# A diffusion block with experts: first modulations' weights on ScalarE's queue, experts' weights split at four places, new order in the first and last rounds

## The chip, the core and the metric

The kernel runs on one core of one Trainium2 chip. The metric is the device time of one execution in microseconds (us); the time of before is the median of three runs. The engines are TensorE (PE, with its weight loads PEld), VectorE (DVE), ScalarE (ACT), GpSimd (POOL) and SyncE (SP), which here only issues DMA transfers. Each engine runs its own instructions in the order in which they are written, and waits on semaphores for the others.

## What is computed

The block has 16 images of 256 tokens by 256 features, a condition vector `c` for each, and six modulation vectors made from it. Cut to what matters:

```python
mod = (silu(c) @ wmod).reshape(16, 6, 1, -1)
sa, ca, ga, sb, cb, gb = (mod[:, k] for k in range(6))
ga = sign(ga) * max(|ga|, 0.25);  gb = sign(gb) * max(|gb|, 0.25)
h = layernorm(x) * (1 + ca) + sa
q, k, v = h @ Wq, h @ Wk, h @ Wv            # 16 heads of 16; rotary on q and k
for each chunk of tokens:                   # decayed linear attention
    out = (q * q_decay) @ kv + ((q @ k.T) * dmask) @ v
    kv  = r_C * kv + (k * k_decay).T @ v
x = x + ga * (rms_norm(out, rms_w) @ Wo)
h = layernorm(x) * (1 + cb) + sb
base = h @ weight.T                         # weight: 256 x 256
w = top 2 of softmax(h @ router_w.T), renormalised, else 0      # 8 experts
experts = sum over e of w[e] * (h @ lora_A[e].T) @ lora_B[e].T * 2.0   # rank 16
x = x + gb * (base + experts)
```

## The kernel before

All weights and all 16 images (`X`) stay on chip. An image b goes through about forty steps, each a small function that waits for its inputs and issues one to some sixty instructions. Large products are done in three matmuls of rounded parts: a tensor is split into a high part (a rounded copy, `..._hi` or `...hi`) and a low part (the difference), and `mm3` adds hi by hi, hi by lo and lo by hi. The weights are split once, by VectorE, in `split_high` and `split_low` (lines 1307 and 1311): piece 1 is `wqkv`'s columns for q and k, piece 2 those for v, piece 3 `wo`, piece 4 `wbase`, piece 5 `wb` (the experts' second matrices). The activations are split for each image: ScalarE writes `hThi` (L817), GpSimd `hTlo` (L1139); likewise `h2Thi`, `h2Tlo`, and `aThi` with VectorE's `aTlo` (L1421).

The order of the work is written out by hand, engine by engine, as a list of calls. The first two images' steps are a list, then comes a loop (`for i in range(2, 13)`), in which a call such as `scores(i)`, `t4(i - 7)` or `lora_b(i - 9)` handles another image, then a list for the last rounds. In round i TensorE does `scores(i)`, `values(i + 1)`, `out_proj(i - 2)`, `t2(i + 1)`, `inter(i)`, `kv(i + 1)`, `pv(i, 0)`, `pv(i, 1)`, `project(i + 2, ...)`, `t1(i + 3)`, and of an image seven or eight behind `t4`, `f1`, `t5`, `base` and `lora_b`.

The steps that the prediction speaks of:

- `first_modulations` (TensorE): `silu(c)` (in `csilu`, from VectorE's `silu`) times the first third of `wmod`. It waits for `ident`, `c_silu` and `wmod1_loaded`. `gates` does the second third, `second_shifts` and `second_scales` the last.
- `stats1`, `mean1` (VectorE, L1320 and L1330), `moments1` (ScalarE), `spreads1` (GpSimd, L1096), `norm1` (ScalarE): the first layer norm. `t1` transposes it, `h_full` modulates it, `h_high` and `h_low` split it. `project` (q and k, halves t = 0 and 1) and `values` need `hTlo` and the split `wqkv`.
- `rot` (VectorE, L1362) and `rotate` (GpSimd): rotary. `t2` transposes q and k. `scores` is q by k, `mask` (VectorE, L1410) multiplies by `dmask` into `pT`, `pv` multiplies by the values, `inter` adds the state's part. `a_high`, `a_low` split the result, `out_proj` multiplies it by `wo`, `gate_attention` (VectorE, L1443) and `add_attention` (GpSimd) add it to `X`. `square_sum` (GpSimd, L1155), `sum_squares` (TensorE) and `mean_square` (VectorE, L1430) make its mean square.
- `t4`, `h2_full`, `h2_high`, `h2_low`: the second norm. `f1` (L344, `ps<-war`) gives the logits and the experts' first product. A chain of eleven small VectorE steps from `largest_logit` to `weigh` turns them into `z` (L1526). `t5` transposes `z`, `z_high` and `z_low` (L1537) split it, `base` and `lora_b` (L347) make the output, `gate_experts` (L1549) and `add_experts` (L1177) add it.

TensorE's results lie in eight banks of accumulator memory. `BANKS` gives the uses of each bank in turn, `take(use, b)` waits until the use before is freed. One bank serves `SC3` (a part of `scores`), then `O0` (attention's result); so `scores(i)` waits until `a_low(i - 1)` has read `O0`. `F1` of an image is free once its `z` is done, `F2` once its output is gated.

SyncE's queue carries the loads, in this order: `cT`, image 0, `wmod`'s first part, its second, image 1, `wqkv`, images 2 and 3, `wmod`'s last part, and so on; later also the spreading of the values (`vx<-v`, four transfers an image), the gates' way through memory (`store_gates`, then `attention_gate` and `experts_gate`) and the stores. ScalarE issues only `ident` and `small`.

## Time and profile of before

| what | us |
|---|---|
| median of three runs | 263.89 (263.78 to 263.92) |
| the profiled execution | 263.3 |
| its span, first to last instruction | 261.5 |
| TensorE busy in the span | 244.3 |
| VectorE, ScalarE, GpSimd busy | 202.4, 196.1, 178.8 |
| DMA: moved, mean rate | 21.43 MB, 82 GB/s |

The profile is taken of one execution. A row of the timeline gives a start, a duration, the engine and the line, what is written and read, and in brackets how long the engine was idle before it and what ended that. A group of instructions is printed as one row when it runs without a break. Matmuls overlap, so the start of the next is a better end than the duration.

### The profile page before, as it was taken

The page shows a single profiled execution, that of the slowest core. Times are in us where ns is not written, and L with a number is a line of the kernel's source. Part 1 is how long each engine was busy: PE and PEld are TensorE (multiplying, and loading weights), DVE is VectorE, ACT ScalarE, POOL GpSimd, SP SyncE. Part 2 cuts the span into 40 slices and gives each one's busy share as a digit, 9 for nine tenths or more (in the row PEclk, how much of TensorE's full clock was granted, in tenths as well). Part 3 has the DMA queues.
Part 4 walks back from the last instruction along what each step waited for, and adds up shares of the span by engine and source line. Part 5 has one row for each costly group of instructions (what it writes and reads, how often), then busy time and mean ns, then how long its engine had stood idle before and what let it go on. Part 6 is the DMA issues. An engine that isn't in the chain of part 4 may idle for free.

```text
span 261.5 us, 11466 instructions
## 1 busy us (share of the span) xinstructions
PE 244.3 (93%) x4392; PEld 218.9 (84%) x4392; DVE 202.4 (77%) x679; ACT 196.1 (75%) x482; POOL 178.8 (68%) x235
## 2 busy tenths in 40 slices
PE   0999798999798999999999999899999999999984
PEld 0778687889697888989898998789899999999973
DVE  2598686778797887989697896848597889798873
ACT  2559888788777889999789797868758785685740
POOL 4279445859476686969396776838476776997863
PEclk9999999999999999999999999999999999999999
DMA  6993303032221403112011040401321110324232
GB/s 188 392 336 80 108 8 90 26 93 48 62 73 33 100 18 112 45 45 60 6 44 40 20 107 3 122 7 60 104 73 55 58 47 18 119 74 140 63 117 85
DMA packets 25381, 21.43 MB, mean 82 GB/s; under 512 B 2528, under 2 KB 24160, under 8 KB 25328
## 3 DMA queue, kind: packets, MB, share of 16 engines
q1 hardware_dynamic: 25040, 20.51, 26.5%
q8 instruction: 35, 0.57, 0.9%
q10 hardware_dynamic: 288, 0.19, 0.2%
q14 instruction: 18, 0.15, 0.2%
HBM read 12.28 MB, written 4.23 MB: 63 GB/s over the span
## 4 chain that ended last, share of the span: by engine, by line
PE 80%; POOL 6%; issue 6%; DVE 4%; DMA 2%; ACT 1%; SPq 0%; DVEq 0%; POOLq 0%; ACTq 0%
PE ps L344 52%; PE ps L347 18%; PE ps L446 5%; PE ps L404 2%; PE ps L559 2%; DMA wmod<-in_wmod 2%; POOL h2Tlo L1148 2%; POOL rstd L1096 1%; POOL X L1177 1%; POOL X L1170 1%; PE ps L525 1%; POOL hTlo L1139 1%; DVE aTlo L1421 1%; DVE pT L1410 0%; DVE rotc L1362 0%
## 5 line engine op out<-in xcount | busy, mean ns | idle before, releaser
L1114 POOL TENSOR_TENSOR qk<-rotc,rots 128x256 f32<-128x256 f32 x32 | 23.7, 741 | 42.9 <-DVE rots L1365 42.9
L344 PE MATMUL ps<-wqkv_hi,hThi 128*128 128x512 f32 (+1 forms) x128 | 47.1, 368 | 0.2 <-POOL hTlo L1139 0.2
L344 PE MATMUL ps<-wqkv_lo,hThi 128*128 128x512 f32 (+1 forms) x128 | 43.2, 338 | 0.0
L344 PE MATMUL ps<-wqkv_hi,hTlo 128*128 128x512 f32 (+1 forms) x128 | 43.2, 338 | 0.0
L1410 DVE TENSOR_TENSOR pT<-ps,dmask 128x1024 f32<-128x1024 f32 x32 | 37.7, 1219 | 6.4 <-PE ps L344 6.4
L1096 POOL TENSOR_TENSOR rstd<-ve,half 128x2 f32<-128x2 f32 x32 | 23.1, 723 | 9.0 <-ACT neg L766 9.0
L344 PEld LDWEIGHTS ps<-wqkv_hi,hThi 128*128 128x128 f32 x128 | 24.1, 188 | 5.4 <-issue 2.4
L1362 DVE TENSOR_TENSOR rotc<-ps,small 128x256 f32<-128x256 f32 x32 | 13.5, 421 | 17.5 <-PE ps L344 17.4
L344 PEld LDWEIGHTS ps<-wqkv_hi,hTlo 128*128 128x128 f32 x128 | 24.1, 188 | 2.9
L1170 POOL TENSOR_TENSOR X<-X,up 128x512 f32<-128x512 f32 x16 | 20.6, 1286 | 7.1 <-DVE up L1443 7.1
L344 PEld LDWEIGHTS ps<-wqkv_lo,hThi 128*128 128x128 f32 x128 | 24.1, 188 | 1.6
L1177 POOL TENSOR_TENSOR X<-X,up 128x512 f32<-128x512 f32 x15 | 19.3, 1287 | 8.7 <-DVE up L1549 8.7
L845 ACT ACTIVATE qk<-ps 128x256 f32<-128x256 f32 x32 | 12.2, 382 | 14.9 <-DVE rots L1365 14.7
L1127 POOL TENSOR_TENSOR kd<-qk,small 64x256 f32<-64x256 f32 (+1 forms) x32 | 20.7, 650 | 2.6 <-ACT qk L845 0.4
L1139 POOL TENSOR_TENSOR hTlo<-hT,hThi 128x512 fp32r<-128x512 f32 x16 | 21.1, 1321 | 1.6 <-ACT hThi L817 1.6
L344 PEld LDWEIGHTS ps<-q_m,kT 32*64 32x64 f32 x1024 | 15.6, 130 | 7.2 <-issue 6.9
L344 PE MATMUL ps<-q_m,kT 32*64 32x128 f32 x1024 | 19.4, 278 | 2.3 <-DVE aTlo L1421 2.3
L1148 POOL TENSOR_TENSOR h2Tlo<-wmod,h2Thi 128x512 fp32r<-128x512 f32 x16 | 20.7, 1293 | 1.1 <-ACT h2Thi L836 1.1
L347 PE MATMUL ps<-pT,vx 128*32 128x64 f32 x1024 | 20.3, 230 | 1.1 <-issue 1.1
L881 ACT ACTIVATE q_m<-ps,small 128x512 f32<-128x512 f32 x32 | 20.2, 687 | 0.0
L347 PEld LDWEIGHTS ps<-pT,vx 128*32 128x32 f32 x1024 | 18.3, 151 | 1.5 <-issue 1.3
L347 PE MATMUL ps<-wbase_hi,h2Thi 128*128 128x256 f32 x64 | 19.1, 299 | 0.3 <-DVE up L1549 0.2
(115 smaller groups left out, 780.6 us busy)
## 6 DMA issues: line engine op xcount, KB each, us to landing
X<-in_x SPq DMA_DIRECT2D x16, 256.0 KB, 4.5
vx<-v SPq DMA_DIRECT2D x64, 64.0 KB, 2.1
out<-X SPq DMA_DIRECT2D x15, 256.0 KB, 2.3
gate_a<-gates_dram SPq DMA_DIRECT2D x16, 128.0 KB, 3.6
gate_b<-gates_dram SPq DMA_DIRECT2D x16, 128.0 KB, 3.0
wmod<-in_wmod SPq DMA_DIRECT2D x3, 512.0 KB, 6.1
wqkv<-in_wqkv SPq DMA_DIRECT2D x1, 768.0 KB, 7.5
dmask<-in_dmask SPq DMA_DIRECT2D x1, 512.0 KB, 9.1
```

Source lines behind the costliest of these rows:

```text
L344: return pe.matmul(out, lhsT, rhs, start=start, stop=stop)
L347: return pe.matmul(out, lhsT, rhs, start=start, stop=stop, skip_group_check=True)
L881: last = act.activation(q_m[b % 2][:, :, :, :, x, :].rearrange("p t n f q -> p t (n f) q"), q[:, :, 1].rearrange("p t (m q) -> p t m q", q ...
L1096: pool.tensor_tensor(rstd[p][:], ve[p][:], half[:], ALU.pow).then_inc(S[f"rstd{x}_done"], 1)
L1114: pool.tensor_tensor(qk[t][b % 2][:, :, :, 0:8].rearrange("p w h d -> p (w h) d"), rotc[t][:], rots[t][:], ALU.add).then_inc(S[f"rotadd{t} ...
L1127: pool.tensor_tensor(kd[b % 2][rows, t], qk[t][b % 2][rows, 1], kdecay[rows].unsqueeze(2).broadcast_to([rows.stop, H, D]), ALU.mult).then_ ...
L1139: pool.tensor_tensor(hT_s[b % 2][1][:], hT[b % 2][:], hT_s[b % 2][0][:].bitcast(F32), ALU.subtract).then_inc(S["hT_split"], 1)
L1148: pool.tensor_tensor(h2T_s[b % 2][1][:], h2T[b % 2], h2T_s[b % 2][0][:].bitcast(F32), ALU.subtract).then_inc(S["h2T_split"], 1)
L1170: pool.tensor_tensor(X[:, b], X[:, b], up[b % 2][:], ALU.add).then_inc(S["x1_done"], 1)
L1177: pool.tensor_tensor(X[:, b], X[:, b], up2[b % 2][:], ALU.add).then_inc(S["out_done"], 1)
L1362: dve.tensor_tensor(rotc[t][:], x[:, :, 0:8], rcos[:, t].unsqueeze(1).broadcast_to([P, 2 * H, 8]), ALU.mult)
L1410: dve.tensor_tensor(pT[t][:].rearrange("p f r n x q -> p (f r) (n x q)"), scores_ps[:, :, t * NH * 2 * C:(t + 1) * NH * 2 * C], dmask[:], ...
```

## The change

The change has three parts.

**Loads.** The first part of `wmod` is issued by ScalarE, as its first instruction and ahead of `ident`, and no longer by SyncE. On SyncE `wqkv` goes ahead of image 1.

**Weights' splits.** `wbase` (piece 4) is split high behind `a_low(1)` in round 2 and low behind `stats2` in the same round; `wb` (piece 5) high behind `largest_logit` in round 5 and low behind `first_two` in round 6. Before, both pieces stood at the end of rounds 3 and 4. `wo` (piece 3) is split between `mask(0, 1)` and `take_state(1)`.

**Order.** The lists for the first two images and for the last rounds are new on all five engines. The loop ends one round earlier, and round 12 is part of the last list.

The diff, cut to its core:

```diff
             load(0)
-            sp.dma_start(wmod[:, :, 0:2 * E], wmod_dram[:, :, 0:2 * E]).then_inc(S["wmod1_loaded"], 16)
             sp.dma_start(wmod[:, :, 2 * E:4 * E], wmod_dram[:, :, 2 * E:4 * E]).then_inc(S["wmodg_loaded"], 16)
+            sp.dma_start(wqkv[:], a["wqkv"].rearrange("(k p) n -> p k n", p=P)).then_inc(S["wqkv_loaded"], 16)
             load(1)
-            sp.dma_start(wqkv[:], a["wqkv"].rearrange("(k p) n -> p k n", p=P)).then_inc(S["wqkv_loaded"], 16)
...
+            store_gates()
             spread_values(0)
             load(8)
-            store_gates()
...
         @block.scalar
         def _(act):
+            act.dma_start(wmod[:, :, 0:2 * E], a["wmod"].rearrange("(k p) n -> p k n", p=P)[:, :, 0:2 * E]).then_inc(
+                S["wmod1_loaded"], 16)
             act.dma_start(ident[:], a["ident"]).then_inc(S["ident_loaded"], 16)
...
+            silu()
             stats1(0)
             mean1(0)
-            silu()
...
-            for i in range(2, 13):
+            for i in range(2, 12):
                 a_low(i - 1)
+                if i == 2:
+                    split_high(4, wbase[:], [w[:] for w in wbase_s], "w2_loaded", 16 * 4)
                 rot(i + 1, 1)
...
                 stats2(i - 3)
+                if i == 2:
+                    split_low(4, wbase[:], [w[:] for w in wbase_s])
                 gate_attention(i - 2)
...
                 largest_logit(i - 7)
+                if i == 5:
+                    split_high(5, wb[:], [w[:] for w in wb_s], "w2_loaded", 16 * 4)
...
                 first_two(i - 7)
+                if i == 6:
+                    split_low(5, wb[:], [w[:] for w in wb_s])
...
                 rot(i + 2, 0)
-                if i == 3:
-                    split_high(4, wbase[:], [w[:] for w in wbase_s], "w2_loaded", 16 * 4)
-                    split_low(4, wbase[:], [w[:] for w in wbase_s])
-                if i == 4:
-                    split_high(5, wb[:], [w[:] for w in wb_s], "w2_loaded", 16 * 4)
-                    split_low(5, wb[:], [w[:] for w in wb_s])
```

On GpSimd `square_sum(0)` moves from behind `h_low(3)` to ahead of `rotate(2, 1)`. On VectorE the first lines go from `stats1(0), mean1(0), silu, stats1(1), take_modulations(0), mean1(1), split_high(1), stats1(2), split_low(1)` to `silu, stats1(0), mean1(0), take_modulations(0), split_high(1), stats1(1), stats1(2), mean1(1), split_low(1)`.

Names of before and of after stand beside lines that differ by a few (L344 is now L347). Here is TensorE's first piece before (`csilu,wmod`: first modulations; `ident,xn`: `t1`; `wmod,csilu`: `gates`; then `project(0, 0)`):

```order
L344 MATMUL ps<-csilu,wmod 128x16 x8
L404 MATMUL ps<-ident,xn0 128x128 x4
L344 MATMUL ps<-wmod,csilu 16x256 x4
L404 MATMUL ps<-ident,xn1 128x128 x4
L344 MATMUL ps<-wqkv_hi,hThi0 128x512
```

And now:

```order
L347 MATMUL ps<-csilu,wmod 128x16 x8
L407 MATMUL ps<-ident,xn0 128x128 x4
L347 MATMUL ps<-wmod,csilu 16x256 x4
L347 MATMUL ps<-wqkv_hi,hThi0 128x512
L347 MATMUL ps<-wqkv_lo,hThi0 128x512
```

The weights' product, `t1(0)` and `gates` are as they were; `t1(1)` (`ident,xn1`) now stands behind both halves of `project(0, ...)`.

VectorE before, from the end of round 3 (`rot(5, 0)`: `rotc0`, `rots0`) into round 4 (`a_low(3)`: `aTlo1`, then `rot(5, 1)`):

```order
L1362 TENSOR_TENSOR rotc0<-ps,small 128x256
L1363 TENSOR_TENSOR rots0<-ps,small 128x32x4
L1365 TENSOR_TENSOR rots0<-ps,small 128x32x4
L1307 CAST wbase_hi<-wbase 128x512
L1311 TENSOR_TENSOR wbase_lo<-wbase,wbase_hi 128x512
L1421 TENSOR_TENSOR aTlo1<-ps,aThi1 128x512
L1362 TENSOR_TENSOR rotc1<-ps,small 128x256
```

VectorE in round 2 now, from `a_low(1)` to `gate_attention(0)` (`up0`):

```order
L1470 TENSOR_TENSOR aTlo1<-ps,aThi1 128x512
L1356 CAST wbase_hi<-wbase 128x512
L1411 TENSOR_TENSOR rotc1<-ps,small 128x256
L1412 TENSOR_TENSOR rots1<-ps,small 128x32x4
L1414 TENSOR_TENSOR rots1<-ps,small 128x32x4
L1459 TENSOR_TENSOR pT0<-ps,dmask 128x1024
L1459 TENSOR_TENSOR pT1<-ps,dmask 128x1024
L1360 TENSOR_TENSOR wbase_lo<-wbase,wbase_hi 128x512
L1492 SCALAR_TENSOR_TENSOR up0<-ps,rrms0,gate_a0 128x256 x2
```

The two pieces of `wbase` are one round earlier and no longer next to each other: the cast lies ahead of `rot(3, 1)`, the difference between the masks and the gated attention.

TensorE at the end before, from `lora_b(13)` (`wb_hi,zThi1`) on (`war`: `f1(15)`; `ident,z0`: `t5(14)`):

```order
L347 MATMUL ps<-wb_lo,zThi1 128x256
L347 MATMUL ps<-wb_hi,zTlo1 128x256
L344 MATMUL ps<-war,wmod 128x136 x4
L525 MATMUL ps<-ident,z0 128x128 x2
L347 MATMUL ps<-wbase_hi,h2Thi0 128x256
L347 MATMUL ps<-wbase_lo,h2Thi0 128x256
```

And now:

```order
L350 MATMUL ps<-wb_lo,zThi1 128x256
L350 MATMUL ps<-wb_hi,zTlo1 128x256
L528 MATMUL ps<-ident,z0 128x128 x2
L347 MATMUL ps<-war,wmod 128x136 x4
L350 MATMUL ps<-wbase_hi,h2Thi0 128x256
L350 MATMUL ps<-wbase_lo,h2Thi0 128x256
```

`f1(15)` and `t5(14)` have changed places.

## Rows read from the trace of the kernel before

**Rows 1.** The page: busy time by engine, and the group of `hTlo`.

```profile
PE 244.3 (93%) x4392; PEld 218.9 (84%) x4392; DVE 202.4 (77%) x679; ACT 196.1 (75%) x482; POOL 178.8 (68%) x235
...
L1139 POOL TENSOR_TENSOR hTlo<-hT,hThi 128x512 fp32r<-128x512 f32 x16 | 21.1, 1321 | 1.6 <-ACT hThi L817 1.6
```

**Rows 2.** TensorE's waits: waited for, us in total, times, longest.

```profile
PE ps L344 <- DMA wmod<-in_wmod: 6.4, 1, 6.4
PE ps L344 <- DVE aTlo L1421: 2.3, 2, 1.4
PE ps L347 <- issue: 1.1, 1, 1.1
```

**Rows 3.** Windows: stretch, its length, busy time by engine, PEclk, DMA share, GB/s.

```profile
0.00:4.14 4.14, 0.00 (x0) 0.00 (x0) 0.00 (x1) 1.51 (x2) 2.13 (x9) 1.00 0.48 117
0.00:6.42 6.42, 0.00 (x0) 0.03 (x1) 1.61 (x7) 1.91 (x4) 2.81 (x10) 1.00 0.67 184
6.42:10.80 4.38, 4.38 (x20) 4.10 (x20) 1.20 (x6) 1.39 (x4) 0.23 (x2) 1.00 1.06 395
200.00:257.91 57.91, 56.54 (x777) 53.52 (x775) 47.73 (x177) 37.79 (x97) 44.44 (x51) 1.00 0.24 73
```

**Rows 4.** DMA issues: `small`, count, size, us to landing.

```profile
small<-in_small ACTq DMA_DIRECT2D x1, 125.0 KB, 5.4
```

**Rows 5.** Timeline, first 15 us: start, us, engine, line, [idle before, releaser].

```profile
6.42 3.57 PE L344 MATMUL ps<-csilu,wmod 128*128 128x16 f32 x16 [6.42 <-DMA wmod<-in_wmod]
...
10.80 0.69 DVE L1307 CAST wqkv_hi<-wqkv 128x1024 fp32r<-128x1024 f32 x1 [0.33 <-DMA wqkv<-in_wqkv]
...
11.55 0.75 DVE L1320 BATCH_NORM_STATS2 stat<-X 128x6 f32<-128x256 f32 x2
...
12.22 1.21 DVE L1311 TENSOR_TENSOR wqkv_lo<-wqkv,wqkv_hi 128x1024 fp32r<-128x1024 f32 x1
...
12.78 1.78 POOL L1139 TENSOR_TENSOR hTlo<-hT,hThi 128x512 fp32r<-128x512 f32 x1 [0.46 <-ACT hThi L817]
...
13.83 0.63 PE L404 MATMUL ps<-ident,xn 128*128 128x128 f32 x4
...
14.62 0.50 PE L344 MATMUL ps<-wqkv_hi,hThi 128*128 128x512 f32 x1 [0.15 <-POOL hTlo L1139]
```

**Rows 6.** Timeline, first rounds: the gates' store, and TensorE's waits.

```profile
24.50 0.50 SPq L290 DMA_DIRECT2D gates_dram<-up  x1
...
30.88 0.58 PE L347 MATMUL ps<-qdT,state 64*64 64x64 f32 x24 [0.94 <-DVE pT L1410]
...
40.73 0.31 PE L344 MATMUL ps<-ones,wmod 128*32 128x1 f32 x16 [0.44 <-POOL wmod L1155]
...
41.31 0.58 PE L347 MATMUL ps<-qdT,state 64*64 64x64 f32 x24 [0.27 <-ACT vk L866]
```

**Rows 7.** Timeline, VectorE and TensorE, in rounds 2 to 4 and 7.

```profile
51.43 0.88 DVE L1443 SCALAR_TENSOR_TENSOR up<-ps,rrms,gate_a 128x256 f32<-128x256 f32 x2 [0.74 <-issue]
...
53.49 0.16 DVE L1430 TENSOR_SCALAR ms<-ps 128x2 f32<-128x2 f32 x1 [0.52 <-PE ps L344]
...
68.06 1.11 DVE L1311 TENSOR_TENSOR wbase_lo<-wbase,wbase_hi 128x512 fp32r<-128x512 f32 x1
...
69.10 0.68 DVE L1421 TENSOR_TENSOR aTlo<-ps,aThi 128x512 fp32r<-128x512 f32 x1
...
70.03 1.20 PE L344 MATMUL ps<-q_m,kT 32*64 32x128 f32 x64 [1.36 <-DVE aTlo L1421]
...
80.10 0.87 DVE L1311 TENSOR_TENSOR wb_lo<-wb,wb_hi 128x256 fp32r<-128x256 f32 x1
...
101.60 0.42 DVE L1362 TENSOR_TENSOR rotc<-ps,small 128x256 f32<-128x256 f32 x1 [0.75 <-PE ps L344]
```

**Rows 8.** Timeline, TensorE, the last images: `lora_b(13)` and `t5(15)`.

```profile
250.16 0.39 PE L347 MATMUL ps<-wb_hi,zThi 128*128 128x256 f32 x1 [0.48 <-DVE zTlo L1537]
...
254.94 0.41 PE L525 MATMUL ps<-ident,z 128*128 128x128 f32 x2 [0.50 <-DVE z L1526]
```

More of the change, by code:

```diff
@@ L305, in _ @@
                 store(i - 10)
+            store(2)
+            experts_gate(5)
             store(3)
+            spread_values(12)
+            attention_gate(11)
+            spread_values(13)
             attention_gate(12)
-            spread_values(13)
             store(4)
@@ L624, in _ @@
             project(1, 1)
+            scores(0)
             t1(2)
-            scores(0)
             t2(1)
@@ L643, in _ @@
             project(3, 0)
+            project(3, 1)
             t1(4)
-            project(3, 1)
-            for i in range(2, 13):
+            for i in range(2, 12):
                 scores(i)
@@ L664, in _ @@
                 project(i + 2, 1)
+            lora_b(3)
+            scores(12)
+            t4(5)
+            values(13)
+            out_proj(10)
+            f1(5)
+            t5(4)
+            sum_squares(11)
+            t2(13)
+            project(14, 0)
+            inter(12)
+            kv(13)
+            pv(12, 0)
+            pv(12, 1)
+            project(14, 1)
+            base(4)
+            t1(15)
             lora_b(4)
+            t4(6)
             scores(13)
             values(14)
-            t4(6)
             out_proj(11)
+            t5(5)
             f1(6)
-            t5(5)
             t2(14)
@@ L679, in _ @@
             project(15, 0)
+            project(15, 1)
+            out_proj(12)
             base(5)
-            project(15, 1)
+            scores(14)
+            t4(7)
+            values(15)
             lora_b(5)
-            scores(14)
-            values(15)
-            t4(7)
-            out_proj(12)
+            f1(7)
             t5(6)
             t2(15)
-            f1(7)
+            inter(14)
             kv(15)
-            inter(14)
             sum_squares(13)
@@ L970, in _ @@
             norm1(5)
+            square(1)
             a_high(1)
-            square(1)
+            plain_dims(3, 0)
             moments1(6)
-            plain_dims(3, 0)
             h_full(4)
             h_high(4)
-            for i in range(2, 13):
+            for i in range(2, 12):
                 plain_dims(i + 1, 1)
@@ L1195, in _ @@
             h_low(2)
+            spreads1(5)
             rotate(2, 0)
             decayed_keys(2, 0)
+            square_sum(0)
             rotate(2, 1)
             h_low(3)
-            square_sum(0)
             decayed_keys(2, 1)
-            spreads1(5)
-            for i in range(2, 13):
+            for i in range(2, 12):
                 root_mean_square(i - 2)
@@ L1216, in _ @@
                 h2_low(i - 7)
+            root_mean_square(10)
+            add_experts(2)
+            square_sum(11)
+            spreads2(7)
             add_experts(3)
+            rotate(13, 1)
+            rotate(13, 0)
+            decayed_keys(13, 0)
+            h_low(14)
+            decayed_keys(13, 1)
+            add_attention(10)
+            spreads2(8)
+            root_mean_square(11)
+            rotate(14, 1)
+            add_experts(4)
             rotate(14, 0)
+            h2_low(5)
+            decayed_keys(14, 1)
             square_sum(12)
-            add_experts(4)
-            rotate(14, 1)
-            decayed_keys(14, 1)
-            root_mean_square(11)
             decayed_keys(14, 0)
@@ L1565, in _ @@
             rot(0, 0)
+            split_low(2, wqkv[:, :, v_columns], [w[:, :, v_columns] for w in wqkv_s])
             mean1(3)
@@ L1621, in _ @@
                 rot(i + 2, 0)
-                if i == 3:
-                    split_high(4, wbase[:], [w[:] for w in wbase_s], "w2_loaded", 16 * 4)
-                    split_low(4, wbase[:], [w[:] for w in wbase_s])
-                if i == 4:
-                    split_high(5, wb[:], [w[:] for w in wb_s], "w2_loaded", 16 * 4)
-                    split_low(5, wb[:], [w[:] for w in wb_s])
-            a_low(12)
+            a_low(11)
+            rot(13, 1)
+            gate_experts(3)
+            mask(12, 0)
@@ new lines, in _ @@
+            mask(12, 1)
+            gate_attention(10)
+            largest_logit(5)
+            mean_square(11)
+            z_low(4)
+            logits_less_max(5)
+            logit_differences(5)
+            experts_ahead(5)
+            expert_ranks(5)
+            rot(14, 0)
+            first_two(5)
+            sum_of_two(5)
+            decayed_queries(13)
+            take_state(13)
+            a_low(12)
+            one_over_sum(5)
+            expert_weights(5)
+            rot(14, 1)
@@ L1775, in _ @@
             gate_experts(13)
+            z_low(14)
             largest_logit(15)
```

349 lines of the change are left out of this document (182 added, 167 removed).

## The prediction

> **What bounds the kernel now.** I read the page first. TensorE is busy 244.3 us of a span of 261.5 us, VectorE 202.4, ScalarE 196.1, GpSimd 178.8 [rows 1]. So the span is TensorE's work plus 17.2 us in which it has none, and this change adds and removes no TensorE work: both kernels issue the same matmuls. What it can win is part of the 17.2 us; what it can lose is new idle time. The clock is no term, since every stretch shows a granted clock of 1.00, which is the 2.4 GHz level [rows 3].
>
> The second view is what TensorE waited for [rows 2]: 6.4 us until the first modulations' weights land, 2.3 us for `aTlo` in two waits, and 1.1 us in one pause that nothing in the trace explains. The timeline adds 0.94 us for a mask (`pT`) [rows 6] and half a microsecond each for `zTlo` and `z` near the end [rows 8]. About 3.6 us more lie behind the last matmul (it ends at 257.9), where the last image is gated, added and stored; the change leaves that piece as it is. The rest is short waits in the first rounds. The timeline is the third view, read at each of these places.
>
> **Start: the weights on ScalarE's queue.** In the trace of before the first matmul starts at 6.42 us, when `wmod`'s first part is there [rows 2, 5]. It was SyncE's third transfer, behind `cT` (16 KB) and an image (256 KB). It will be issued some 1 us earlier, beside them. The transfers share bandwidth: 117 GB/s over the first 4.14 us and 184 over the first 6.42 are 0.48 and 1.18 MB [rows 3]. If the new queue is served first, weights, `ident` and `cT` (0.59 MB) are in at about 4.6 us: 0.48 MB by 4.14, then 0.11 MB at the 0.70 MB per 2.28 us between the two rows. If both queues get half, 576 KB are through when twice that has moved, at 6.3 us, and nothing is won. `small`, the transfer that ScalarE's queue already had while the other was full, took 5.4 us for 125 KB [rows 4], so "served first" isn't safe. I take 5.2 us. `silu` now goes ahead of the statistics, so that `csilu` doesn't become the wait. Two things are late next: `ident` now sits behind the weights on the same queue, and TensorE waits for it first (some 0.2 us, in the 5.2).
>
> The Trainium skill (DMA: Bandwidth & Descriptors, section "Issuing engines are not separate DMA queues") says that transfers issued by different engines run on the same 16 DMA engines and interleave, so a second issuer saves only issue time. Of the issue times the trace shows `small`'s low share, which agrees. By that rule alone TensorE would start at about 6.3 us; that is a rival below.
>
> How much of 1.2 us survives? The work behind it is `first_modulations`, `t1(0)`, `gates`, then `project(0, 0)` at 14.62 [rows 5]. With the start 1.2 earlier, `gates` ends near 12.6. But `project` waits for the split of `wqkv`. That transfer landed at 10.80 [rows 5] and now has 256 KB less ahead: at 395 GB/s [rows 3] 0.65 us, so 10.15. Behind it VectorE does `split_high` 0.69, statistics of images 1 and 2 at 0.75 each, `split_low` 1.21 [rows 5], and a small mean between them (0.2, an estimate): 13.8 us. `hTlo` ran 1.78 us to 14.56 [rows 5]; its chain starts about 1.2 earlier, so 13.3. Hence `project(0, 0)` at about 13.9, 0.7 earlier. TensorE then idles between `gates` and `project`, and `t1(1)` (0.6 [rows 5]), which was hidden ahead of `project`, is behind it now. Net by `values(1)`: 0.1 to 0.2. **The early transfer alone is worth little.**
>
> **First rounds.** `scores(0)` now precedes `t1(2)`, so its masks start 0.45 us sooner; TensorE waited 0.94 for them before `inter(0)` at 30.88 [rows 6]. Gain 0.5. `square_sum(0)` goes ahead of `rotate(2, 1)` and `h_low(3)` on GpSimd, which ends the 0.44 at `sum_squares(0)`. The 0.27 behind it, `inter(1)` waiting for `vk`, stays or grows to 0.7, because TensorE comes there earlier [rows 6]. `split(3)` of `wo` moves to where VectorE waited. I count 0.5 for the rest, so **start and first rounds together 1.2 us**. Ends: all these waits gone and the start unhindered, 2.0; or a longer wait for `split_low`, since it and `hTlo` slow each other (`hTlo` took 1.78 us there, against a mean of 1.32; [rows 1, 5]), -0.2. `store_gates` moves ahead of `spread_values(0)` on SyncE and holds it until the gates are in memory. Before, that store was issued at 24.50, behind the values' transfers [rows 6]; if it is issued no later now, the values follow at 25 to 27.5 and land by 29.5, and `pv(0, 0)` comes behind `inter(0)`, near 31. That cover is some 1.5 us; if it is gone TensorE waits for the difference.
>
> **Experts' weights.** In rounds 3 and 4 both halves of a split stood between `rot` and `a_low`. `wbase_lo` begins at 68.06 and takes 1.11 us; `aTlo` then begins at 69.10 and ends at 69.78, and `scores(4)` starts at 70.03, 1.36 us late, so TensorE was free at 68.67 [rows 7]. With `wb_lo` (0.87) it is the same one round later; the two make the 2.3 of [rows 2]. `scores` needs `aTlo` since it takes the bank that `aTlo` reads. Without `wbase_lo` alone `aTlo` would have ended at 68.67, and without its cast too some 0.4 before TensorE wanted it; so nothing else is late, as in the later rounds of the loop, where TensorE has no gap. At the new places the four pieces meet VectorE's own waits. In round 2 it waits 0.74 ahead of the gated attention and 0.52 ahead of `ms`: 1.26 against `wbase_lo`'s 1.11 [rows 7]. The cast `wbase_hi`, at most the 0.69 of `wqkv_hi`'s twice-as-large piece [rows 5], lies ahead of `rot(3, 1)`, whose projection is only just being computed then. `wb`'s two pieces (a shorter cast, and 0.87) lie in rounds 5 and 6; a later round has a wait of 0.75 ahead of `rotc` alone [rows 7], and what stands between is not on TensorE's path until `state` and `qdT`, a round later. `base(0)`, the first user, comes in round 8. **Gain 2.3 us**; ends 2.3 and 1.5, the latter if a piece pushes a mask or a gate late.
>
> **End.** From 200 to 257.91 us TensorE is busy 56.5 of 57.9 [rows 3], so 1.4 us is all that order can give there. The two visible pieces are 0.48 for `zTlo` and 0.50 for `z` [rows 8]. `z_low(13)` now stands ahead of image 14's routing on VectorE, and `t5(13)` ahead of `lora_b(12)`: the 0.48 should go. `f1(15)` goes behind `t5(14)`, which takes 0.2 us of cover from image 15's routing, while `z_low(14)` (0.3) leaves that routing: the 0.50 stays within 0.1. `pv(15, 1)` and `out_proj(15)` come earlier by one image's work, which keeps the last image's attention off the path. **Gain 0.5 us**; ends 1.4 and -1.2 (the nearest row for an order that misses is a wait of about 0.5 for `z`; two or three of these).
>
> The pause of 1.1 us I leave in. **Sum**: 1.2 + 2.3 + 0.5 = 4.0. Span 261.5 - 4.0 = 257.5. The profiled execution took 263.3 for its span of 261.5, so 259.3, and the median of before is 0.6 above that execution: **259.9 us**.
>
> **Rivals.**
> 1. *The first rounds give nothing.* `project(0, 0)` is held by `split_low`, and a later wait eats the masks' gain. For: the window between `gates` and `split_low`. Against: the mask wait has one clear cause. 261.1 us.
> 2. *The shared DMA engines.* Both queues get half, TensorE starts at 6.3 as before. `gates` ends at 13.7, `hTlo` near 14.2, so `project` starts at 14.3: 0.4 of the 1.2 is lost. 260.3 us. This is what the Trainium skill's section named above would make of it.
> 3. *The splits' waits only move.* VectorE's gaps in rounds 2, 5 and 6 are less than its pieces, GpSimd slows them beside it (`wbase_lo` took 1.11 for a half-size piece), and half of the 2.3 comes back. 261.0 us.
> 4. *Slower: VectorE's routing sets the end.* Each image's `f1` needs the bank that the image before holds until its `z`. If the new order costs each of the last ten images the 0.5 us that image 15's `t5` waits [rows 8], that is 5.0 in place of the 0.5 gained: 263.9 - 3.5 + 5.0 = 265.4 us. It decides from 0.35 us an image on. Against: VectorE is busy 47.7 of 57.9 us there [rows 3], so it has 1 us an image.
> 5. *The pause goes too*, since it is bound to nothing in the program: 258.8 us.
> 6. *The end's order misses by about 1.5*: 261.4 us.
>
> **How the numbers follow.** Forecast, 258.9 to 260.9, each term near its value: 0.52. First rounds nothing 0.12, shared engines 0.08, splits moved 0.08, end missed 0.06, pause gone 0.10, slower 0.04. The range 258.3 to 262.0 holds the forecast, the pause and the single misses; two misses at once, or the slower rival, lie outside. A measurement of this kernel tells about 0.2% (0.5 us) from no change. Slower by more than that has 0.04, within it 0.03 (several misses at once), faster 0.93.
>
> **What the profile would show.** Right: a first matmul at about 5.2 us, `project(0, 0)` near 13.9, no wait of TensorE for `aTlo` in rounds 3 and 4, TensorE idle for some 13 us in all, `wbase_lo` behind the masks of round 2. Wrong: TensorE waiting for `wqkv_lo` past 14.5, for `vx` in round 0, a wait for `pT` or `state` in rounds 3 to 7, or several waits for `z`, `h2Tlo` or `up` after 200 us.

## The result and the profile after

The changed kernel takes 262.02 us (median of seven runs, 261.21 to 262.5), the kernel before took 263.78 beside it. The ratio is 0.9936, with a 95% interval of 0.9919 to 0.9954: faster by 1.8 us, where 4.0 were forecast. The profiled execution took 262.02 us for a span of 260.2, against 263.3 and 261.5, so 1.28 us of the gain can be followed in the traces. The page of after, busy time of each engine, and what TensorE waited for (in total, times, longest), which answer to [rows 1, 2]:

```profile
PE 245.9 (95%) x4392; PEld 218.8 (84%) x4392; DVE 202.7 (78%) x679; ACT 195.2 (75%) x482; POOL 178.8 (69%) x235
```

```profile
PE ps L347 <- DMA ident<-in_ident: 6.0, 1, 6.0
PE ps L350 <- issue: 0.9, 1, 0.9
PE ps L350 <- ACT vk L888: 0.7, 1, 0.7
PE ps L350 <- DVE pT L1459: 0.7, 1, 0.7
PE ps L347 <- issue: 0.6, 1, 0.6
PE ps L528 <- DVE z L1575: 0.5, 1, 0.5
PE ps L350 <- DVE up L1598: 0.4, 2, 0.2
PE ps L350 <- DVE qdT L1427: 0.3, 1, 0.3
```

The 2.3 us for `aTlo` are gone and the wait for `zTlo` too. New are a wait for `ident` in place of `wmod`, 0.6 with no releaser named, 0.3 for `qdT`, a second one for `up`, and `vk` grew from 0.27 to 0.7.

**Where the time went.** The two kernels issue the same matmuls, so one place of TensorE's work can be compared in both timelines: the start of a group of matmuls in before, less its start in after, is the lead there. I use five places: the first matmul of `out_proj(0)` (49.76 us in before), `sum_squares` of images 1, 4 and 10 (53.11, 87.83, 166.60; the group `ps<-ones,wmod` x16, one an image), and the last row (257.63). Between places the lead changes only by what happens there.

| stretch, by before's time | forecast | lead gained in after |
|---|---|---|
| start and first two images, to 49.76 | 1.2 | 0.47 |
| round 2, to 53.11 | 0 | -0.82 |
| rounds 3 and 4, to 87.83 | 2.3 | 2.38 |
| the loop on, to 166.60 | 0 | -0.03 |
| the pause at 167 (1.13, now 0.86) | 0 | 0.27 |
| the last lists, to 257.63 | 0.5 | -0.99 |
| sum | 4.0 | 1.28 |

One term was right to 0.1 us. One loss stood nowhere in the forecast, one gain was less than half of what I gave it, and one term had the wrong sign. The timelines of after (start, duration, engine and line, what is written and read, idle before it and what ended that) show how. First the start, TensorE and VectorE, which answers to [rows 5]:

```profile
6.01 3.60 PE L347 MATMUL ps<-csilu,wmod 128*128 128x16 f32 x16 [6.01 <-DMA ident<-in_ident]
9.67 1.11 PE L407 MATMUL ps<-ident,xn 128*128 128x128 f32 x4
14.28 0.50 PE L347 MATMUL ps<-wqkv_hi,hThi 128*128 128x512 f32 x1
```

```profile
5.90 0.75 DVE L1369 BATCH_NORM_STATS2 stat<-X 128x6 f32<-128x256 f32 x2 [1.12 <-DMA X<-in_x]
9.85 0.68 DVE L1356 CAST wqkv_hi<-wqkv 128x1024 fp32r<-128x1024 f32 x1
```

And the DMA issues of the first 16 us of after (KB each, median us from issue to landing):

```profile
wmod<-in_wmod ACTq DMA_DIRECT2D x1, 512.0 KB, 4.2
ident<-in_ident ACTq DMA_DIRECT2D x1, 64.0 KB, 4.7
cT<-in_cT SPq DMA_DIRECT2D x1, 16.0 KB, 3.0
```

`wmod` landed at 4.9 us, close to the 5.2 forecast. But `ident`, behind it on the same queue, landed at 5.9, and image 0, beside it on the other queue, at 5.9 too (it was 4.14). So the first matmul came at 6.01, and `project(0, 0)` at 14.28 in place of 14.62.

Round 2 of after, VectorE and TensorE:

```profile
50.15 1.81 DVE L1360 TENSOR_TENSOR wbase_lo<-wbase,wbase_hi 128x512 fp32r<-128x512 f32 x1
51.88 0.86 DVE L1492 SCALAR_TENSOR_TENSOR up<-ps,rrms,gate_a 128x256 f32<-128x256 f32 x2
```

```profile
52.85 0.69 PE L347 MATMUL ps<-vk,kd 64*64 64x64 f32 x24 [0.59 <-issue]
```

`wbase_lo` took 1.81 us, where [rows 7] had 1.11. GpSimd's row beside it:

```profile
50.12 1.28 POOL L1177 TENSOR_TENSOR hTlo<-hT,hThi 128x512 fp32r<-128x512 f32 x1
```

`gate_attention(0)` (`up`, L1492) stands behind it. Of accumulator bank 0 `BANKS` says `WO`, then `KV1`: `kv(3)` (`ps<-vk,kd`) may not write before `gate_attention(0)` has read `out_proj(0)`. It began 0.11 us behind its end. TensorE was idle for 0.59 us, and from `inter(2)` (`ps<-qdT,state`, at 51.68) to `kv(3)` it took 1.17 us in place of before's 0.40.

The end of after, TensorE:

```profile
210.80 0.36 PE L350 MATMUL ps<-wbase_hi,h2Thi 128*128 128x256 f32 x1 [0.30 <-DVE qdT L1427]
243.51 0.36 PE L350 MATMUL ps<-wbase_hi,h2Thi 128*128 128x256 f32 x1 [0.18 <-DVE up L1598]
253.66 0.41 PE L528 MATMUL ps<-ident,z 128*128 128x128 f32 x2 [0.51 <-DVE z L1575]
254.25 0.36 PE L350 MATMUL ps<-wbase_hi,h2Thi 128*128 128x256 f32 x1 [0.19 <-DVE up L1598]
```

`zTlo`'s 0.48 is gone and `z`'s 0.5 has stayed, both as forecast. New are a wait for `qdT(15)` (it frees the bank that `base(6)` takes) and a second one for `up` (before had one of 0.19).

### The profile page after: what moved, and what is told of

Same layout as the page of the kernel before. It is cut to its first block, busy times and chain, and to the rows that moved or that the text cites. A ratio compares the mean times of both kernels' runs of the same rounds, so it can differ in the third digit from the quotient of the medians.

```text
span 260.2 us, 11466 instructions
## 1 busy us (share of the span) xinstructions
PE 245.9 (95%) x4392; PEld 218.8 (84%) x4392; DVE 202.7 (78%) x679; ACT 195.2 (75%) x482; POOL 178.8 (69%) x235
## 4 chain that ended last, share of the span: by engine, by line
PE 89%; DVE 3%; ACT 2%; issue 2%; DMA 2%; POOL 1%; SPq 0%; DVEq 0%; ACTq 0%; POOLq 0%
PE ps L347 55%; PE ps L350 22%; PE ps L449 5%; PE ps L562 3%; PE ps L407 3%; DMA X<-in_x 2%; PE ps L528 1%; POOL hTlo L1177 1%; DVE up L1598 1%; DVE pT L1459 0%; ACT q_m L903 0%; ACT xn L805 0%; ACT hT L817 0%; DVE stat L1369 0%; DVE X L1871 0%
## 5 line engine op out<-in xcount | busy, mean ns | idle before, releaser
L347 PE MATMUL ps<-wqkv_hi,hThi 128*128 128x512 f32 (+1 forms) x128 | 47.2, 369 | 0.2
L347 PE MATMUL ps<-wqkv_lo,hThi 128*128 128x512 f32 (+1 forms) x128 | 43.3, 338 | 0.0
L347 PE MATMUL ps<-wqkv_hi,hTlo 128*128 128x512 f32 (+1 forms) x128 | 43.2, 338 | 0.0
L347 PEld LDWEIGHTS ps<-wqkv_hi,hThi 128*128 128x128 f32 x128 | 24.0, 188 | 5.9 <-issue 2.3
L347 PEld LDWEIGHTS ps<-wqkv_hi,hTlo 128*128 128x128 f32 x128 | 24.1, 188 | 2.9
L347 PEld LDWEIGHTS ps<-wqkv_lo,hThi 128*128 128x128 f32 x128 | 24.1, 188 | 1.6
L1165 POOL TENSOR_TENSOR kd<-qk,small 128x256 f32<-128x256 f32 (+1 forms) x32 | 19.8, 621 | 2.3 <-POOL qk L1152 0.5
L347 PEld LDWEIGHTS ps<-q_m,kT 32*64 32x64 f32 x1024 | 15.6, 130 | 5.1 <-issue 4.5
L347 PE MATMUL ps<-q_m,kT 32*64 32x128 f32 x1024 | 19.7, 278 | 0.1
```

The source lines that it names most:

```text
L347: return pe.matmul(out, lhsT, rhs, start=start, stop=stop)
L1165: pool.tensor_tensor(kd[b % 2][rows, t], qk[t][b % 2][rows, 1], kdecay[rows].unsqueeze(2).broadcast_to([rows.stop, H, D]), ALU.mult).then_ ...
```

## The experiments

Fifteen kernels. Times are medians with their own kernel before beside them (263.70 to 263.86). Five parts of the change can be put in or left out by themselves: the loads, the first lists, the splits, the last lists, and, as a new variant, "gate": `wbase`'s low split behind `gate_attention(0)`. The leads are against the trace of before, as above.

| kernel | parts | us | ratio, 95% | lead at 49.76 | 53.11 | 87.83 | 166.60 | end |
|---|---|---|---|---|---|---|---|---|
| after | all four | 262.02 | 0.9919 to 0.9954 | 0.47 | -0.35 | 2.03 | 2.00 | 1.28 |
| e1 | splits | 261.66 | 0.9883 to 0.9940 | -0.47 | -0.92 | 1.50 | 1.46 | 1.24 |
| e2 | loads | 265.12 | 1.0032 to 1.0077 | -1.24 | -1.24 | -1.35 | -1.39 | -0.29 |
| e3 | first | 264.00 | 0.9992 to 1.0044 | -0.37 | -0.37 | -0.49 | -0.51 | -0.76 |
| e4 | last | 264.03 | 0.9988 to 1.0024 | -0.23 | -0.23 | -0.27 | -0.32 | -0.85 |
| e5 | loads, first | 263.17 | 0.9966 to 1.0006 | 0.38 | 0.38 | 0.24 | 0.20 | 1.31 |
| e6 | loads, first, splits | 261.58 | 0.9905 to 0.9953 | 0.24 | -0.54 | 1.89 | 1.88 | |
| e7 | e6 with gate | 261.49 | 0.9893 to 0.9938 | 0.17 | 0.14 | 2.53 | 2.48 | 2.49 |
| e8 | after, `ident` first | 262.04 | 0.9920 to 0.9958 | -0.22 | -1.02 | 1.35 | 1.34 | 1.92 |
| e9 | e7, SyncE waits for `cT` | 261.55 | 0.9888 to 0.9949 | -0.65 | -0.65 | 1.74 | 1.71 | 1.37 |
| e10 | e7, `values(2)` first | 260.84 | 0.9873 to 0.9934 | -0.54 | -0.55 | 1.76 | 1.78 | 2.95 |
| e11 | after with gate | 260.95 | 0.9882 to 0.9935 | 0.10 | 0.10 | 2.56 | 2.51 | 1.50 |
| e12 | e11, `out_proj(13)` first | 263.62 | 0.9986 to 1.0024 | -0.19 | -0.19 | 2.21 | 2.21 | -0.40 |
| e13 | splits with gate | 261.46 | 0.9878 to 0.9926 | -0.46 | -0.46 | 1.91 | 1.87 | 3.04 |
| e14 | e13 with last | 261.76 | 0.9906 to 0.9946 | -0.82 | -0.82 | 1.57 | 1.54 | 1.01 |
| e15 | e13 with first | 261.50 | 0.9884 to 0.9946 | -0.34 | -0.38 | 2.04 | 2.00 | 3.14 |

In the profiled execution of e6 the granted clock had a mean of 0.95 (of 2.4 GHz) from 166 to 200 us and 1.00 elsewhere, so its lead at the end is left out.

### The four parts alone: e1 to e4

e1 is the kernel before with the splits moved:

```diff
             a_low(i - 1)
+            if i == 2:
+                split_high(4, wbase[:], [w[:] for w in wbase_s], "w2_loaded", 16 * 4)
...
             stats2(i - 3)
+            if i == 2:
+                split_low(4, wbase[:], [w[:] for w in wbase_s])
             gate_attention(i - 2)
```

> The kernel before, and of the change only the split of wbase and wb at the four new places. The prediction's term: both aTlo waits of rounds 3 and 4 (1.36 and 0.98 us) go and nothing comes: 2.3 us, 261.5. Theory from the traces of before and after: wbase's low split stands ahead of gate_attention(0) and takes 1.1 to 1.8 us there; kv(3) needs the bank that gate_attention(0) reads, so about 0.6 comes back in round 2: 1.7 us, 262.1. Rival 3 (the waits only move to the bank and to lora_b): 0.7 us, 263.1.

e2 moves the loads alone:

```diff
-            sp.dma_start(wmod[:, :, 0:2 * E], wmod_dram[:, :, 0:2 * E]).then_inc(S["wmod1_loaded"], 16)
...
+            act.dma_start(wmod[:, :, 0:2 * E], a["wmod"].rearrange("(k p) n -> p k n", p=P)[:, :, 0:2 * E]).then_inc(
```

> The kernel before, and of the change only the loads: the first part of wmod as ScalarE's first transfer, wqkv ahead of image 1. The prediction's term for the start: first matmul at 5.2, project(0,0) 0.7 earlier: 263.1. Theory from the traces: ident, now behind wmod on the same queue, lands near 5.9, and image 0 lands 1.7 later than before and with it xn(0), so t1(0) stands where it stood (9.7 to 9.8): 0 to 0.3 us, 263.5 to 263.8.

e3 takes the five lists of the first two images, e4 those of the last rounds. One line of each:

```diff
+            silu()
             stats1(0)
             mean1(0)
-            silu()
```

```diff
-            for i in range(2, 13):
+            for i in range(2, 12):
```

> The kernel before, and of the change only the new lists of the first two images, with the old loads and the old places of the splits in the loop. The prediction gave the first rounds 0.5 for the masks and 0.5 for the rest, the start left out: up to 1.0, 262.8. Theory from the traces (scores(2) of after was 0.46 earlier than before, of which 0.1 to 0.3 stood before scores(0) already): 0.2 to 0.4, 263.4 to 263.6.

> The kernel before, and of the change only the new lists of the last rounds (round 12 to the end). The prediction's term: 0.5 faster, 263.3; its rival 6: nothing. Theory from the traces: after was 2.0 ahead at 163 us and 1.3 ahead at the end of its span, so the last lists lose 0.5 to 0.7: 264.3 to 264.5, slower than before.

Measured: -2.2, +1.3, +0.1 and +0.2 us. The splits alone give as much as the whole change. In e1's trace rounds 3 and 4 give 2.42 (from -0.92 to 1.50) and round 2 costs 0.45: net 1.97, between the prediction's 2.3 and the theory's 1.7.

The loads alone make the kernel slower. Here is e2's start, VectorE and TensorE:

```profile
5.94 0.75 DVE L1321 BATCH_NORM_STATS2 stat<-X 128x6 f32<-128x256 f32 x2 [5.94 <-DMA X<-in_x]
7.46 0.19 DVE L1284 TENSOR_TENSOR csilu<-cT,ctmp 128x32 f32<-128x32 f32 x1
```

```profile
7.76 3.56 PE L343 MATMUL ps<-csilu,wmod 128*128 128x16 f32 x16 [7.76 <-DVE csilu L1284]
```

With the old list VectorE waits for image 0 first and makes `csilu` after its statistics. Image 0 now lands at 5.9, so the first matmul waits until 7.76. Both theories missed this, since both read the start with `silu` already ahead. It is the new first list that makes the new loads bearable: e5, with both, is 0.6 faster than before and 1.95 faster than e2. The costs of the two alone (1.3 and 0.1) do not add.

e4's median does not tell it from before; its lead falls by 0.53 behind 166.60.

### The start: e5, e8, e9

> The kernel before with the loads and the new first lists, and with the old places of the splits and the old last lists. If loads and first lists belong together (silu ahead of stats1(0) takes image 0, now late, out of the first matmul's path): as far ahead as after was at the first out_proj, 0.5: 263.3. If their costs alone simply add (1.3 and 0.1 slower): 265.2. The prediction's terms for the start and the first rounds: 1.2, 262.6.

e5 came out as the theory said: 263.17, lead 0.38 at `out_proj(0)`; its interval, 0.9966 to 1.0006, just holds no change. How the start's time varies from one execution to the next has to be taken out before a single trace is read, though: with the old loads and lists (before, e1, e4, e13, e14) the lead there is 0, -0.47, -0.23, -0.46 and -0.82, so the trace of before was the best of five. With both new (after, e5, e6, e7, e11, e12) it is 0.47, 0.38, 0.24, 0.17, 0.10 and -0.19. The means are -0.40 and 0.20: **by the traces the start and the first rounds are worth 0.6 us**, half of the 1.2 forecast. The medians do not confirm it. Three pairs of kernels differ in loads and first lists alone: e5 is 0.6 faster than before, but e6 (261.58) is only 0.1 faster than e1 (261.66), and e7 (261.49) is no faster than e13 (261.46). With the new lists and the old loads (e3, e15) it is -0.37 and -0.34, no gain at all. e3's TensorE shows what is missing there:

```profile
6.00 3.57 PE L344 MATMUL ps<-csilu,wmod 128*128 128x16 f32 x16 [6.00 <-DMA wmod<-in_wmod]
14.85 0.48 PE L344 MATMUL ps<-wqkv_hi,hThi 128*128 128x512 f32 x1 [1.18 <-DVE wqkv_lo L1311]
```

It has `wmod` on SyncE's queue, and its first matmul starts at 6.00, as in after. What it lacks is `wqkv` ahead of image 1: `project(0, 0)` waits 1.18 for `wqkv_lo`. Here a race shows. With the old loads `wqkv_lo` can begin only at 12.2 to 13.1, near GpSimd's `hTlo`. Where `wqkv_lo` is first (before 12.22, e1 12.38, e14 12.30) it takes 1.21 us. Where `hTlo` is first (e3, e4, e13, e15) it takes 1.75 to 2.23, and TensorE waits 0.81 to 1.18 for it. With the new loads and lists it begins at 11.9 to 12.6, always first, and takes 1.19 or 1.20. So of the two loads that were moved it is the order of `wqkv` and image 1 that seems to pay, and not the second queue. That is argued from the traces: no kernel moves one load alone.

Two kernels ask why. e8 is after with two lines exchanged, e9 adds a wait:

```diff
-            act.dma_start(wmod[:, :, 0:2 * E], a["wmod"].rearrange("(k p) n -> p k n", p=P)[:, :, 0:2 * E]).then_inc(
-                S["wmod1_loaded"], 16)
             act.dma_start(ident[:], a["ident"]).then_inc(S["ident_loaded"], 16)
+            act.dma_start(wmod[:, :, 0:2 * E], a["wmod"].rearrange("(k p) n -> p k n", p=P)[:, :, 0:2 * E]).then_inc(
+                S["wmod1_loaded"], 16)
```

> After with ident ahead of wmod's first part on ScalarE's queue. If the late ident is what holds the start back (first matmul at 6.0 where the prediction had 5.2): first matmul near 5.2 and 0.7 to 0.9 faster, 261.2. If image 0 holds it (it lands at 5.9, beside wmod, and xn(0) ends at 9.6 whatever the first matmul does): t1(0) stands at 9.6 to 9.7 again and the time is that of after, within 0.2.

```diff
             load(0)
+            sp.wait_ge(S["c_loaded"], 16)
             sp.dma_start(wmod[:, :, 2 * E:4 * E], wmod_dram[:, :, 2 * E:4 * E]).then_inc(S["wmodg_loaded"], 16)
```

> The kernel of e7_no_last_gate, and SyncE waits for cT's landing (at 3.0) between issuing image 0 and wmod's second part. If the transfers share one bandwidth (rival 2), image 0 and wmod's first part have it to themselves for longer: image 0 lands 0.5 to 1.2 earlier than 5.9, t1(0) starts near 8.8 to 9.2, and wqkv lands later by up to the 2 us of the wait, past the 9.8 at which VectorE wants it, which takes some or all of it back: 0 to 0.5 faster than e7. If image 0 is late because wmod's first part alone holds it up, it lands at 5.9 again and wqkv's delay shows as a loss of 0.5 to 1.5.

In e8 `ident` lands after 2.2 us and `wmod` then becomes the late one. Its issues and its first matmul:

```profile
wmod<-in_wmod ACTq DMA_DIRECT2D x1, 512.0 KB, 4.9
ident<-in_ident ACTq DMA_DIRECT2D x1, 64.0 KB, 2.2
```

```profile
6.25 3.57 PE L347 MATMUL ps<-csilu,wmod 128*128 128x16 f32 x16 [6.25 <-DMA wmod<-in_wmod]
9.65 1.09 PE L407 MATMUL ps<-ident,xn 128*128 128x128 f32 x4
```

`t1(0)` starts at 9.65, where it stood in after, and the median is the same (262.04), as the second alternative had it, but not by its reason. Image 0 lands at 5.39 here (VectorE's first statistics start then), and `t1(0)` stands behind TensorE's own first matmul, which came no earlier than 6.25. Behind it `hTlo` took 2.17 us, and the lead at `out_proj(0)` is 0.69 below after's. e9 takes SyncE's later transfers away for a while, and image 0 still lands only at 5.87 (VectorE's first statistics start there), while VectorE waits 0.57 for `wqkv` and `hTlo` then holds TensorE 1.2 us. Its lead at `out_proj(0)` is 0.82 below e7's, as the second alternative had it; its median is e7's within 0.1. So what image 0 competes with is `wmod`'s first part, and not what comes behind: it lands at 5.9 to 6.4 beside `wmod`'s first part, at 5.39 with `ident` ahead of that part (e8), and at 4.1 to 4.9 where that part stands behind it (before, e1, e3, e4, e13, e14). `cT`, image 0, `ident` and `wmod`'s first part are 848 KB. The first matmul starts at 6.0 whether `wmod` stands on the one queue (e3 6.00, e4 6.04, e13 5.97) or on the other (after 6.01, e5 5.96, e6 6.00, e7 5.97, e10 6.03). Slower starts are there with either: 6.42 in before, 6.19 in e15, 6.39 and 6.70 in e1 and e14 (there it is `csilu`, behind image 0's statistics, that is late), 6.13 in e11 and 6.31 in e12. Only e9, where SyncE holds its later transfers back, is earlier, at 5.75. The Trainium skill (DMA: Bandwidth & Descriptors, section "Issuing engines are not separate DMA queues") says that transfers of different issuers run on the same 16 engines and interleave; the eight traces at 5.96 to 6.04 agree.

### Round 2 and the last lists: e6, e7, e10 to e15

e6 is after with the old last lists. e7 and e11 put the low split behind the gate:

```diff
-                if i == 2:
-                    split_low(4, wbase[:], [w[:] for w in wbase_s])
                 gate_attention(i - 2)
+                if i == 2:
+                    split_low(4, wbase[:], [w[:] for w in wbase_s])
```

> After with the old last lists (loads, first lists and splits of the change). If the new last lists cost 0.5 to 1.0, as the leads at the last matmul say: 261.0 to 261.5, faster than after. If they give 0.5, the prediction's term: 262.5.

> The kernel of e6_no_last with wbase's low split behind gate_attention(0) in round 2 in place of ahead of it. If what round 2 loses is kv(3)'s wait for the bank that gate_attention(0) reads: its wait of 0.59 goes and the kernel is 0.5 to 0.6 faster than e6. If the wait only moves behind another step of VectorE's (largest_logit has nothing to do in round 2; stats1(7), the means and take_state(3) are later by the split in both): the same as e6.

> After with wbase's low split behind gate_attention(0): what e7 is, but with the new last lists. Round 2 gives 0.6: 261.4. Against e7 it measures the last lists again: theory 0.4 to 1.0 slower than e7, rival (the prediction's term) 0.5 faster.

Round 2 of e7, VectorE and TensorE:

```profile
51.27 0.88 DVE L1444 SCALAR_TENSOR_TENSOR up<-ps,rrms,gate_a 128x256 f32<-128x256 f32 x2 [0.74 <-issue]
52.06 0.68 DVE L1312 TENSOR_TENSOR wbase_lo<-wbase,wbase_hi 128x512 fp32r<-128x512 f32 x1
```

```profile
52.37 0.66 PE L343 MATMUL ps<-vk,kd 64*64 64x64 f32 x24
```

The gated attention starts 0.6 earlier and `kv(3)` has no wait. Round 2 costs 0.82, 0.78 and 0.80 of lead in after, e6 and e8, 0.45 in e1, and 0.00 to 0.04 in the eight kernels with gate. e11 is 1.1 us faster than after by the medians, 0.25 more than round 2 can explain; e7 is only 0.1 faster than e6. The pause, below, shows why medians can differ so.

The same split takes 0.68 us here against 1.81. The lengths go by one rule. `hTlo` ends at 51.40 in after and the split at 51.96; in e1 51.97 and 52.52; in e6 51.59 and 52.14; and in before GpSimd's `qk` beside it ends at 68.63 and the split at 69.17. The split ends 0.54 to 0.56 us after GpSimd's instruction, whenever it began: it stands still until then. (`wb_lo`, half its size, ends 0.28 after GpSimd's `qk`, at 80.97 against 80.69 in before.) The Trainium skill (SBUF — State Buffer, section "SBUF: two separate sides") says that VectorE, reading two operands from SBUF, and GpSimd take their shared pair of ports for a whole instruction, and the other is fully blocked; these four rows agree. With the gate first the split begins at 52.06, behind `hTlo` (to 51.69) and ahead of `add_attention` (from 52.76). Beside GpSimd's short `rstd` (2 elements a partition, 51.66 to 52.35) it shows no loss, so the rule is read from the large instructions alone.

e12 tried to cover the new waits of the last lists:

```diff
             pv(14, 1)
+            out_proj(13)
             base(6)
             t4(8)
             scores(15)
-            out_proj(13)
```

> The kernel of e11_after_gate with TensorE's out_proj(13) ahead of base(6), t4(8) and scores(15). If the new last lists lose 0.3 at base(6), which waits for qdT(15) to free its bank, and about as much in scores(15), which waits for a_low(14): both waits are covered by out_proj(13), and the kernel is 0.3 to 0.6 faster than e11. If the waits are covered elsewhere anyway, or gate_attention(13), now earlier, pushes the masks of image 15 back: the same or slower.

It was 2.7 us slower than e11: the slower side of its expectation, but by another way. TensorE of e12:

```profile
211.54 0.39 PE L347 MATMUL ps<-wo_hi,aThi 128*128 128x256 f32 x1 [1.23 <-DVE raw L1448]
218.67 0.50 PE L347 MATMUL ps<-war,wmod 128*128 128x136 f32 x2 [0.78 <-DVE pT L1459]
```

`out_proj` takes bank 0, which `kv(15)` had just filled: it waits 1.23 until `take_state(15)` (`raw`) has read it, and `scores(15)` and its mask come 2.5 us later. The place of `out_proj(13)` behind `scores(15)` covers that read. This is the trap of round 2 again, from its other side.

e13 and e14 measure the last lists once more, without the new start, and e15 the first lists.

> The kernel before and the four split places, wbase's low split behind gate_attention(0); old loads, old first and last lists. The splits then give the whole of the two aTlo waits with nothing lost in round 2: 2.3 to 2.4, 261.4; against e1_splits 0.2 to 0.5 faster.

> The kernel of e13_splits_gate with the new last lists. By the leads of the traces (after, e4, e11): 0.5 to 1.0 slower than e13, 262.1, with new waits for qdT(15) of 0.3 and for up, and the lead at the last matmul below the one at 197 us. By the medians of e7 and e11: 0.5 faster, 260.9. If the last lists are worth nothing: the same within 0.2.

> The kernel of e13_splits_gate with the new first lists and the old loads. If the first lists alone carry the start's gain: 0.3 to 0.5 faster than e13 and equal to e7. If they need wqkv's earlier landing (e3_first waited 1.2 for wqkv_lo, with the old loads): 0.2 to 0.4 slower than e7, and no faster than e13.

e13 has the whole 2.37 of rounds 3 and 4 and no loss before (261.46). e15 (261.50) is no faster than it, as the second alternative said, but by the medians it is no slower than e7 either.

The last lists by medians: e4 against before +0.2, after against e6 +0.4, e11 against e7 -0.5, e14 against e13 +0.3. That is 0.1 on average and settles no sign. The traces do for the profiled executions, once the pause is taken out. It stands inside `pv(11, ...)`, behind the 51st of its 64 matmuls in every kernel, and its length differs: 1.13 in before, 0.86 in after, 1.14 in e7 and e11, 1.41 or 1.42 in e1, e3 and e6, 0.86 in e4, e12 and e14, 1.50 in e9, and no row at all in e2, e5, e8, e10, e13 and e15. TensorE of e1, and the same matmuls of e13 in one unbroken group:

```profile
167.80 0.47 PE L347 MATMUL ps<-pT,vx 128*32 128x64 f32 x13 [1.41 <-issue]
```

```profile
164.88 1.61 PE L347 MATMUL ps<-pT,vx 128*32 128x64 f32 x64
```

A kernel whose pause is shorter than before's 1.13 gains the difference there, so I take 1.13 less its own pause off the lead that it gains from 166.60 to the end. In the nine kernels with the old last lists what is left lies between -0.03 and 0.06 (e1: -0.22 + 0.28 = 0.06; e13: 1.17 - 1.13 = 0.04). With the new ones it is -0.99 in after, -0.80 in e4, -0.55 in e8, -1.00 in e11 and -0.80 in e14. **In these five executions the new last lists lose 0.55 to 1.0 us.** The medians, over more executions, show less, and the traces cannot tell why. What tells the five apart is `scores(15)`, TensorE's 64 matmuls, here of after, e11, e14 and e8:

```profile
212.82 1.69 PE L347 MATMUL ps<-q_m,kT 32*64 32x128 f32 x64
```

```profile
212.54 1.73 PE L347 MATMUL ps<-q_m,kT 32*64 32x128 f32 x64
```

```profile
213.30 1.46 PE L348 MATMUL ps<-q_m,kT 32*64 32x128 f32 x64
```

```profile
212.68 1.21 PE L347 MATMUL ps<-q_m,kT 32*64 32x128 f32 x64
```

The next group starts 1.62, 1.66, 1.39 and 1.14 us behind theirs (1.43 in e4). In all eleven traces with the old last lists it is 1.13 or 1.14. e8, the only one of the five without the pause at 167, is also the only one without this stretch (e12, with `out_proj(13)` moved, has the pause and not the stretch). So the new last lists lose 0.55 by their order and 0.25 to 0.52 more in a second place. Of the 0.55 the rows name little: e8 has 0.29 for `qdT`, 0.18 for `up` and about 0.1 ahead of `t5(14)`, and 0.48 for `zTlo` is gone. The rest, over 0.4, is in steps between calls that are too short for a row of their own.

e10 was a try to better e7: TensorE's `values(2)` ahead of `scores(1)`, so that `vk(2)` frees its bank in time.

```diff
-            scores(1)
             values(2)
+            scores(1)
```

> The kernel of e7_no_last_gate with TensorE's values(2) ahead of scores(1). inter(1) waits 0.70 for ScalarE's vk(2), which frees the bank. If that wait is a loss of its own: it goes, pv(1,0) follows the masks without one, and the kernel is 0.5 to 0.7 faster than e7 (lead at out_proj(0) 0.5 to 0.7 higher). If it only moves to the masks, which come 1.4 later: the same.

The wait for `vk` went and another came. TensorE of e10:

```profile
41.78 0.30 PE L343 MATMUL ps<-ones,wmod 128*32 128x1 f32 x16 [1.43 <-DVE pT L1411]
```

`sum_squares(0)` takes the bank that the mask reads, and the mask is later by `values(2)`. The lead at 49.76 is 0.7 below e7's, worse than either alternative. The median (260.84) is lower than e7's all the same, within the two intervals. e10's profiled execution was without the pause.

## Why the prediction was right or wrong

**Rounds 3 and 4** (2.3): right, with its reason. 2.38 in after, 2.42 in e1, 2.37 in e13. Nothing else was late there.

**Round 2** (0): the step that failed is "1.26 against `wbase_lo`'s 1.11". Of the 1.26 only the 0.74 lies ahead of the gated attention, where the piece was put; the 0.52 lies behind it. By the prediction's own rows 1.11 in a gap of 0.74 was 0.37 late. The prediction also took the duration from another place, and asked only whether VectorE had the time. It asked neither what the piece takes beside `hTlo` (1.81), nor who waits for `gate_attention(0)`, which stands behind it. The clause "what stands between is not on TensorE's path" was written of rounds 5 and 6; it is false for round 2, by the bank. Rival 3 had the gaps that are too small and the slowing by GpSimd, at 1.15 us, but not the bank; it was 0.8 (0.45 in e1), and e7, e11 and e13 take it back.

**Start and first rounds** (1.2): the mechanism was right in part, the size was double. `wmod` did land at 4.9. The failed step is "served first ... 5.2": what is needed for the first matmul and for `t1(0)` is four transfers, and their sum arrives at 6.0 by either queue. The prediction named `ident` behind `wmod` and gave it 0.2; it was 1.1. It did not see that image 0 pays for `wmod` (4.14 to 5.9). Rival 2, the shared engines, had `project(0, 0)` at 14.3 (it was 14.28) and 0.8 for the whole; the traces and e5 have 0.6, two other pairs of medians 0.1 and 0.0. That it comes from `wqkv` ahead of image 1 and from the masks (`scores(0)` before `t1(2)`; their wait fell from 0.94 to 0.67) is argued, not tried one by one. The wait for `vk` grew from 0.27 to 0.7, as written.

**Last lists** (0.5): wrong in sign, -0.99 in after. "The 0.48 should go" and "the 0.50 stays" both hold. The failed step is that the sum was made from the waits that would go, with no count of those that the new order brings: 0.30 for `qdT`, 0.18 for `up`, 0.13 ahead of `t5(14)`, smaller ones that no row names, and 0.48 in `scores(15)`. Rival 6 (-1.0 for the end, 261.4 in all) had the end's size; the range had no room for it together with round 2.

**The pause** (0): 0.27 less in after. It is bound to a place in the program, against what rival 5 said, but not to a length, and in six of seventeen traces it isn't there. The last section shows what it goes with.

With the terms as they were measured, 0.6 for the start, 2.38 - 0.82 for the splits, and -0.55 to -1.0 for the end, the sum is 1.2 to 1.6 us; the medians have 1.8. **What would be kept**: the loads, the first lists and the splits with gate, and the old last lists. That is e7, 2.49 ahead at the last matmul with a pause like before's, against 1.28 for after and 1.50 for e11. Its median (261.49) is 0.5 below after's. e11 with the new last lists has 260.95, so which of the two is the faster kernel the times leave open; both beat before and, by medians, after. And e13, which is before with nothing but the splits moved, has 261.46: what the times confirm is the splits.

## What to carry to other kernels

A piece of work fits into an engine's gap only if nothing behind it on that engine frees a buffer that another engine is about to take: read the table of buffers beside the list, and add to the piece's duration what the other user of its ports will run beside it. A transfer that is brought forward takes its bytes' time from those it is brought past, so count the bytes that the first step needs in all. And when an order is written anew, the waits that will go are only half of the sum: ask at each moved call what it waits for in the new place.
